# Attention's order of work in rounds, and expert outputs weighted before they are sent back

### Which function is being tuned?

```python
h = concat([patches @ W_tok, w_txt[x_txt]])            # (16, 164, 256)
n = layernorm(h)
q_lat = (n @ W_dq.T @ W_uq.T) per head @ k_eff          # latent attention, causal, 16 heads
att = softmax(causal(q_lat @ c_kv.T / 4))
h = h + (att @ c_kv) @ v_eff
n = layernorm(h); residual = h
xn = layernorm(n) * ln_gamma + ln_beta
abel_out = gelu(xn @ abel_w + abel_b)
topw, topi = top_k(xn @ moe_gate_w + moe_gate_b, 2); topw = softmax(topw)
eo_e = gelu(xn @ ew1[e] + eb1[e]) @ ew2[e] + eb2[e]     # for the two chosen experts
moe_out = sum(topw_e * eo_e)
for i in range(3): moe_out = moe_out @ expm(gens[i])
gate = sigmoid(concat([abel_out, moe_out]) @ gc_w + gc_b)
out = h + n + abel_out * (1 - gate) + moe_out * gate
```

### What was edited?

In attention the products of the neighbouring pairs get fixed places inside the rounds (before the transposes of texts, before those of patches, after the values); the second norm's dense product and choice of experts move from one pair later to two; the first and the last two pairs are unrolled; the copy of the normed rows goes from ScalarE to VectorE. The weights of a row's two experts are worked out with its slots and travel in its row, in columns D + 3 and D + 4. In the expert loop the output is weighted as it is evicted, with the weighted bias prepared by ScalarE, and eviction comes ahead of the index step. In the tail GpSimd adds the two outputs, and TensorE transposes one pair ahead.

```diff
 def pair_loop(eng, body):
-    body(0, 0, True, False)
-    with eng.Fori(0, (PAIRS - 2) // 2) as i: ...
-    body(PAIRS - 1, (PAIRS - 1) % 2, False, True)
+    body(0, 0, 0)
+    body(1, 1, 1)
+    with eng.Fori(0, (PAIRS - 4) // 2) as i: ...
+    body(PAIRS - 2, 0, PAIRS - 2)
+    body(PAIRS - 1, 1, PAIRS - 1)
 # TensorE, one round of attention (a = j + 1, c = j - 1, e = j - 2)
+def before_texts(j, k, par, at):      # k 0: turn_x(a), turn_xn(e); k 1: turn_y_texts
+    ...                               # k 2: heads_t(wuq); k 3: values(a)
+def before_patches(j, k, at):         # waits until those are copied out of banks 6 and 7
+    ...
+def after_values(j, k, par, at):      # k 0: abel_and_gate(e); k 1: latents(a), turn_y_patches
+    ...                               # k 2: heads_t(ket); last pair: horner(5), (4), (3)
 score(n, par, k, 0)
-if k == 1 and not first: turn_y(1 - par, TEXTS_45)
+if k == 0 and at > 1: ranks(j - 3, 0, RANKS, False)
 score(n, par, k, 1)
+before_texts(j, k, par, at)
 pe.wait_ge(s_probs, n)
-turn_probs(rp)                        # texts 0, patches 0, patches 1, texts 1
-weigh_values(q, 0, prev_par, pg); weigh_values(q + 1, 1, prev_par, pg)
-...                                   # k 0: turn_x(a), values(j); k 1: latents(a); k 2: heads_t x2
-...                                   # k 3: turn_xn(c), abel_and_gate(c)
+turn_texts(0, rp); turn_texts(1, rp)
+before_patches(j, k, at)
+turn_patches(0, rp); turn_patches(1, rp)
+weigh_values(q, prev_par, pg)
+after_values(j, k, par, at)
 # TensorE, behind the last pair
+horner(2, range(3), (5, 6, 7)); horner(1, range(3), (5, 6, 7))
 turn_xn(PAIRS - 1, ...); ...; abel_and_gate(PAIRS - 1, ...)
+pe.wait_ge(s_hr_ev, 3 * (TERMS - 1)); ranks(PAIRS - 1, 7, 0, True)
 ...
+pe.wait_ge(s_slots_ready, PAIRS)
 squarings = ...
 # ScalarE, one round: what stood between y_out and probs
-if k == 0: x_out(a); v_out(j, par)
-if k == 1: lat_out(a)
-if k == 2: q_out(a, 1 - par, 6); k_out(a, 1 - par, 0, 4)
-if k == 3: xn_out(c)
+# x_out, q_out, v_out go to the head of rounds 0, 2, 3; xn_out goes to VectorE
 probs(n, k % 2)
+if k == 1: lat_out(a)
+if k == 2: k_out(a, 1 - par, 0, 6)
 # VectorE, expert loop
 where_back:
+    dve.scalar_tensor_tensor(out=wrow[p][:], in0=second[p][:], scalar=tok[p][:, D + 4:D + 5],
+                             in1=tok[p][:, D + 3:D + 4], op0=ALU.mult, op1=ALU.add)
 down_out:
-    dve.tensor_tensor(eo[p], ps[:, 4 + p, 0:D], eb2[e], ALU.add)
+    dve.wait_ge(s_eb2w, t + 1)
+    dve.scalar_tensor_tensor(out=eo[p], in0=ps[:, 4 + p, 0:D], scalar=wrow[p][:, 0:1], in1=eb2w[p][:],
+                             op0=ALU.mult, op1=ALU.add)
 in the loop:
-    where_back(t + 2, p, 16 * i + 48)
-    down_out(t, p, 16 * i + 16)
+    down_out(t, p, 16 * i + 16)
+    where_back(t + 2, p, 16 * i + 48)
 # ScalarE, expert loop
 tokT_out(t + 2, p)
+bias(t, p)                            # eb2w[p] = eb2[e] * wrow[p]
 gelu(t + 1, 1 - p)
 # tail
-ACT weighted(j, p): moe[p] = G[:, 0:D] * wt1;  DVE mix(j, p): moe[p] += G[:, D:2 * D] * wt2
+POOL: moe[p] = G[:, 0:D] + G[:, D:2 * D], pair by pair, when the pair is loaded and moe[p] is transposed
-PE: for j: rotate(j)                  # transposes of j, then products of j
+PE: turn_moe(0); for j: turn_moe(j + 1); rotate(j)
```

More of the change, by code:

```diff
@@ L220, in early_fusion_program @@
         rowid = sb("rowid", [128, TILES])
-        gap, wt1, wt2, zab, zmo = (sb(n, [128, TILES]) for n in ("gap", "wt1", "wt2", "zab", "zmo"))
+        zab, zmo = (sb(n, [128, TILES]) for n in ("zab", "zmo"))
+        gap = sb("gap", [128, 2, 3])
+        share = sb("share", [128, 2, 3])
+        wrow = [sb(f"wrow{k}", [128, 1]) for k in range(2)]
+        eb2w = [sb(f"eb2w{k}", [128, D]) for k in range(2)]
         cnti = sb("cnti", [128, E], I32)
@@ L575, in _ @@
                     in_=eo[t % 2], in_offset=None).then_inc((s_back0, s_back1)[t % 2], 16)
+            for j in range(PAIRS):
+                p = j % 2
+                pool.wait_ge(s_pair_ld[j], 32)
+                if j > 1:
+                    pool.wait_ge(s_m_tr, j - 1)
+                pool.tensor_tensor(moe[p][:, 0:2, :], G[:, 3 * j:3 * j + 2, 0:D], G[:, 3 * j:3 * j + 2, D:2 * D], ALU.add)
+                pool.tensor_tensor(moe[p][0:PROWS, 2, :], G[0:PROWS, 3 * j + 2, 0:D], G[0:PROWS, 3 * j + 2, D:2 * D],
+                                   ALU.add).then_inc(s_mix, 1)
         @block.tensor
@@ L678, in turn_patches, with weigh_values @@
                 last.then_inc(s_pp_tr, 1)
[L680 to L704, removed]
+            def weigh_values(q, p, g):
+                for b in range(2):
+                    pe.wait_ge(s_pt_txt, q + 1 + b)
+                    for i in range(4):
+                        h = 4 * g + i
+                        if i == 3 and b == 1:
+                            pe.wait_ge(s_pt_patch, q + 2)
+                        text = b * NPATCH
+                        pe.matmul(ps[32 * i:32 * i + 32, 4 + b, text:text + NTXT], Vt[p][:, b, VW * h:VW * h + 32],
+                                  PTt[b][:, i, :], start=True, stop=False, skip_group_check=True)
+                for b in range(2):
+                    r = slice(64 * b, 64 * b + NPATCH)
+                    for i in range(4):
+                        h = 4 * g + i
+                        at = NPATCH * (1 - b)
+                        last = pe.matmul(ps[32 * i:32 * i + 32, 4 + b, 0:NQ], Vp[p][r, VW * h:VW * h + 32],
+                                         PTp[i // 2][r, i % 2, at:at + NQ], start=False, stop=True, skip_group_check=True)
+                    last.then_inc(s_pv, 1)
             def turn_y(p, tiles):
@@ L769, in horner, with turn_y_texts, turn_y_patches @@
                     product(bank, XT[:, g], EX[:, g], k == 1).then_inc(s_hr_mm, 1)
-            TEXTS_45 = ((0, 0, 4), (1, SECOND, 5))
-            PATCHES_4 = ((2, PATCHES_AT, 4),)
-            def round_(j, k, par, first, last):
-                n = 4 * j + k
-                a = j + 1
-                c = j - 1
-                no_prev = first and k == 0
+            def turn_y_texts(p, bank):
+                turn_y(p, ((0, 0, bank), (1, SECOND, bank + 1)))
+            def turn_y_patches(p, bank):
+                turn_y(p, ((2, PATCHES_AT, bank),))
@@ new lines, in before_texts @@
+            def before_texts(j, k, par, at):
+                n = 4 * j + k
+                a, c, e = j + 1, j - 1, j - 2
+                q = 2 * n - 2
+                last = at == LAST
+                if k == 0:
+                    if not last:
+                        if at == 0:
+                            pe.wait_ge(s_k0_cp, 1)
+                            pe.wait_ge(s_k1_cp, 1)
+                        turn_x(a)
+                    else:
+                        pe.wait_ge(s_x_scaled, 2)
+                        horner(5, (0, 1), (6, 7))
+                    if at > 1:
+                        pe.wait_ge(s_yt, q)
+                        turn_xn(e, par, 4)
+                if k == 1 and at:
+                    pe.wait_ge(s_yt, q)
+                    pe.wait_ge(s_ag_ev, e + 2)
+                    turn_y_texts(1 - par, 6)
+                if k == 2 and not last:
+                    pe.wait_ge(s_lat_cp, a + 1)
+                    heads_t(wuq, lat[:, 0, :], 6, s_q_mm)
+                if k == 2 and last:
+                    pe.wait_ge(s_hr_ev, 3)
+                    horner(4, (0, 1), (6, 7))
+                if k == 3 and not last:
+                    pe.wait_ge(s_k0_cp, a + 1)
+                    pe.wait_ge(s_k1_cp, a + 1)
+                    values(a, 6)
+                if k == 3 and last:
+                    pe.wait_ge(s_hr_ev, 6)
+                    horner(3, (0, 1), (6, 7))
@@ new lines, in before_patches @@
+            def before_patches(j, k, at):
+                a, c = j + 1, j - 1
+                last = at == LAST
+                if k == 0 and not last:
+                    pe.wait_ge(s_xT_cp, a + 1)
+                if k == 0 and last:
+                    pe.wait_ge(s_hr_ev, 2)
+                if k == 1 and at:
+                    pe.wait_ge(s_y_ev, 2 * c + 1)
+                if k == 2 and not last:
+                    pe.wait_ge(s_q_cp, a + 1)
+                if k == 2 and last:
+                    pe.wait_ge(s_hr_ev, 5)
+                if k == 3 and not last:
+                    pe.wait_ge(s_v_cp, a + 1)
+                if k == 3 and last:
+                    pe.wait_ge(s_hr_ev, 8)
@@ new lines, in after_values @@
+            def after_values(j, k, par, at):
+                n = 4 * j + k
+                a, c, e = j + 1, j - 1, j - 2
+                q = 2 * n - 2
+                last = at == LAST
+                if k == 0 and at == 0:
+                    pe.wait_ge(s_q_cp, 1)
+                    values(0, 4)
+                if k == 0 and at > 1:
+                    abel_and_gate(e, (6, 7, 4), q + 1)
+                if k == 1:
+                    if not last:
+                        pe.wait_ge(s_xT_cp, a + 1)
```

(154 more changed lines are left out.)

267 lines of the change are left out of this document (130 added, 137 removed).

### What did one profiled run look like?

The page is one execution under the profiler, slowest core; times in us unless marked ns, Lnnn a source line. Parts: engine busy times, 40 slices in busy tenths (PEclk is TensorE's granted clock), DMA queues, the critical chain, the costliest instruction groups (busy, mean ns, idle before and its releaser), DMA issues.

```text
span 691.6 us, 15594 instructions
## 1 busy us (share of the span) xinstructions
PE 597.2 (86%) x4988; PEld 470.3 (68%) x4994; DVE 371.4 (54%) x1039; ACT 296.8 (43%) x702; POOL 154.2 (22%) x171
## 2 busy tenths in 40 slices
PE   3688898888988888898998999999999999997575
PEld 2455665655656566565776777788999999996353
DVE  7647765694757659576656333222323323334386
ACT  1134655464544646455453311244444444443341
POOL 7400002024060411506041620012222222222000
PEclk9898999999999999999999999999999999999699
DMA  9849999001010000101000260036766667773932
GB/s 279 264 124 346 349 349 322 4 1 42 0 41 0 12 29 0 41 0 38 5 20 25 76 236 0 0 127 199 214 205 220 208 210 219 209 216 107 274 116 78
DMA packets 65773, 90.02 MB, mean 130 GB/s; under 512 B 5936, under 2 KB 46864, under 8 KB 65616
## 3 DMA queue, kind: packets, MB, share of 16 engines
q1 hardware_dynamic: 60368, 75.54, 35.8%
q0 software_dynamic: 5376, 14.11, 5.8%
HBM read 51.40 MB, written 38.22 MB: 130 GB/s over the span
## 4 chain that ended last, share of the span: by engine, by line
PE 41%; issue 25%; DVE 12%; POOL 9%; ACT 6%; DMA 3%; SPq 1%; DVEq 1%; POOLq 0%; ACTq 0%
PE ps L583 11%; PE ps L748 9%; POOL eod L573 7%; PE ps L666 3%; PE ps L696 3%; PE ps L624 3%; ACT arena L1017 3%; PE ps L701 3%; ACT arena L1057 2%; DMA arena<-in_patches 2%; DVE arena L1364 2%; POOL xrow L533 2%; PE ps L709 1%; POOL xrow L532 1%; PE ps L675 1%
## 5 line engine op out<-in xcount | busy, mean ns | idle before, releaser
L1017 ACT ACTIVATE arena<-ps 128x164 f32<-128x164 f32 (+4 forms) x320 | 146.7, 500 | 238.7 <-PE ps L666 66.1
L583 PE MATMUL ps<-arena 128*72 128x256 f32 (+5 forms) x264 | 77.0, 451 | 20.8 <-DMA arena<-in_patches 14.6
L942 PE MATMUL ps<-arena 128*128 128x128 f32 x768 | 93.8, 275 | 0.6 <-ACT arena L1017 0.6
L951 PE MATMUL ps<-arena 128*128 x384 | 91.0, 379 | 0.0
L942 PEld LDWEIGHTS ps<-arena 128*128 128x128 f32 x768 | 89.5, 192 | 0.9 <-ACT arena L1017 0.8
L573 POOL DMA_INDIRECT eod<-arena,backi x48 | 46.2, 963 | 188.0 <-DVE arena L1575 188.0
L1199 ACT ACTIVATE arena<-ps,eb1T 128x128 f32<-128x128 f32 x192 | 54.9, 368 | 70.3 <-PE ps L942 70.3
L583 PEld LDWEIGHTS ps<-arena 128*128 128x128 f32 (+1 forms) x264 | 49.2, 193 | 43.2 <-DMA arena<-in_patches 14.7
L748 PE MATMUL ps<-arena 128*128 128x256 f32 x304 | 69.9, 381 | 5.4 <-ACT arena L1017 4.9
L951 PEld LDWEIGHTS ps<-arena 128*128 128x128 f32 x384 | 69.1, 190 | 8.0
L1575 DVE TENSOR_TENSOR arena<-ps,arena 128x256 f32<-128x256 f32 x48 | 20.4, 425 | 99.4 <-PE ps L951 99.4
(11 more groups left out here) (194 smaller groups left out, 876.9 us busy)
## 6 DMA issues: line engine op xcount, KB each, us to landing
arena<-in_ew SPq DMA_DIRECT2D x56, 512.0 KB, 3.7
xg<-blank SPq DMA_DIRECT2D x21, 1088.0 KB, 12.9
arena<-xg SPq DMA_DIRECT2D x48, 136.0 KB, 2.9
arena<-eod SPq DMA_DIRECT2D x8, 512.0 KB
out<-arena SPq DMA_DIRECT2D x16, 128.0 KB
arena<-in_patches SPq DMA_DIRECT2D x1, 1296.0 KB
arena<-eod SPq DMA_DIRECT2D x8, 144.0 KB
arena<-in_eb SPq DMA_DIRECT2D x1, 1024.0 KB, 8.8
```

What stands on the lines that cost most here:

```text
L583: last = pe.matmul(o, a, b, start=(n == 0), stop=(n == len(pairs) - 1))
L942: last = pe.matmul(ps[:, 1 + p, m * 128:(m + 1) * 128], w1[p][:, k, m * 128:(m + 1) * 128], tokT[p][:, k, :], start=(k == 0), stop=(k == 1))
L951: last = pe.matmul(ps[:, 4 + p, 0:D], hidT[p][:, k, :], w, start=(k == 0), stop=(k == 3))
L1017: return act.activation(o, i_, ACT.Copy)
```

### How long did it take before?

| | |
|---|---|
| median of 3 runs | 692.61 us (692.33 to 695.95) |
| profiled execution, its own time | 693.5 us |
| its span | 691.6 us |
| TensorE (PE) busy | 597.2 us, 86% |
| VectorE busy | 371.4 us, 54% |
| ScalarE busy | 296.8 us, 43% |
| GpSimd busy | 154.2 us, 22% |
| load of a token tile (136 KB), issue to landing | 2.1 / 2.9 / 4.6 us (least, median, most) |
| load of an expert's first weights (512 KB), issue to landing | 3.7 us, median |

### What did the forecast say?

The prediction took TensorE as nearly the limit in attention and the limit in the expert loop, with a VectorE-and-transposes cycle in the tail. Sum: 692.6 - 19 + 4 + 7 - 7 = 678 us, range 664 to 695.

### Did it help?

The kernel now needs 1.8% more time.

The changed kernel takes 705.39 us (median of 4 runs, 704.18 to 705.89) where the kernel before takes 692.47 us: a ratio of 1.0176, 95% interval 1.0139 to 1.0213. It is slower by 12.9 us. The profiled execution took 705.89 us, with a span of 704.1 us, and TensorE's mean granted clock fell from 0.967 to 0.928.

The account below looks back on a forecast made before the run.

Parts of the forecast that it names:

- about half the gap back, 2.7 us on each of seven pairs, minus 19 us: Attention: of about 5 us of TensorE waits per pair of sequences, the new order wins back about half, minus 19 us.
- ScalarE took its exponential late: Attention: TensorE's waits come from ScalarE evicting a next-pair product before the exponential that the next transposes need.
- plus 4 us for TensorE's wait for the last choice of experts: Behind attention: TensorE waits for the last pair's choice of experts, formerly under the last Horner step; plus 4 us.
- The expert loop, plus 7 us: Expert loop: token load waits for an index step behind the eviction; tile late by 0.15 us on 46 tiles.
- The tail, minus 7 us: Tail: mix to GpSimd, transposes a pair ahead, minus 6 us; minus 1 us at the start, two steps becoming one.
- The step that it would then be TensorE's, 3.7 us a pair: Tail: a pair's cycle of 4.6 us through VectorE's sums, mix and transposes becomes about 3.7 us of TensorE's work.
- The other side: Whole kernel: late token load at full cost and attention's waits only moving give about 700 us; slower by over 0.5%: 0.14.
- the late token tile at its full cost, 20 us: Expert loop, in the slower case: the late token load costs the full 0.45 us a tile, 20 us.
- attention's waits only moved, for some 5 us: Attention, in the slower case: the waits only move instead of shrinking, for some 5 us.

### Why was the prediction wrong?

The forecast was 678 us with a range of 664 to 695 us, faster with a chance of 0.76. The kernel takes 705.39 us, slower. The stages of the two traces say where: attention up to the last pair gained nothing, the stretch from there to the expert loop lost 9.2 us, the loop lost 9.7 us, and the tail gained 6.5 us. Against the forecast's terms, attention is off by its 19 us, the stretch behind it by 5.2 us, the loop by 2.7 us and the tail by 0.5 us, which make up the 27.4 us that lie between 678 and 705.39 us.

**Main cause: one wait in attention.** In the changed order TensorE computes an earlier pair's ranks (the number of each row among the rows of its expert) between the two halves of the scores at the start of each pair. The ranks need VectorE's choice of experts, which stands at the very end of the round before; the scores and transposes that VectorE needs next stand behind the ranks. So the two engines wait in turn, TensorE 2.56 us for the counts and then VectorE 4.6 us for the transposes, and the clock is granted at half from within that wait on. With the ranks alone moved behind the scores and transposes the kernel took 677.71 us, 27.7 us less (0.982 of the kernel before), and a middle pair 35.3 us instead of 41.1 us.

**The step that failed: about half the gap back, 2.7 us on each of seven pairs, minus 19 us.** Attention up to the last pair gained nothing (327.4 us in both). At the third pair's first maximum, before the wait first stands, the changed kernel was 7.1 us ahead (118.9 against 126.0 us); the later pairs gave that back. The step took TensorE's waits before, 5 us a pair, as what the order could win, and did not ask which waits the new order makes: it never followed, instruction by instruction, what stands ahead of each wait on TensorE and on VectorE in round 0. The reason behind it, that ScalarE took its exponential late, was sound in part. Of TensorE's 5.6 us of waits in a middle pair before, this row (engine and line, releaser: us in total, times, longest) is the exponential's share:

```profile
PE ps L666 <- ACT arena L1058: 1.8, 2, 1.4
```

In the changed kernel no wait of a middle pair ends with it. With the ranks moved, a pair is 5.2 us shorter than the 40.5 us before: its waits shrink by 2.25 us, near the 2.7 us forecast, and its busy time by 2.95 us, in part because the clock stands at 1.00 instead of 0.96. That this kernel comes to the forecast's 678 us is luck: attention then wins 29 us where 19 were forecast, and the routing and the loop still lose more than forecast.

**The clock was left out.** The prediction had no term for it. In the changed kernel it stood at 0.87 over a middle pair, against 0.96 before. With five products that nobody reads put into the wait, the clock stayed at 1.00, a middle pair took 37.9 us instead of 41.1 us, and the kernel took 692.97 us, 12.4 us less than the changed kernel, though nothing else in the program was changed. The wait in this loop thus cost twice: itself and the slower work behind it. The Trainium skill, TensorE: Matmul & The Clock Gate, section "HAM oscillation — how this bites in real kernels", says that waits inside a loop can throw the clock back to half in every turn, and that regrouping the loop's work cures it. This trace agrees, with 0.87 in the pair and 1.00 once the order was mended, though the wait here, 2.56 us, is shorter than those of the page's example.

**The step behind attention, plus 4 us for TensorE's wait for the last choice of experts, was mis-sized: it is 9.2 us, 20.0 us lost less 10.8 us won.** The prediction saw one pair's routing (choice of experts, ranks and what they need) lose its cover. It overlooked that the change leaves two pairs' routing behind attention, and that Horner's step 3, too, which had covered the chain, was moved ahead of it. Horner's last result is out 10.8 us earlier, and the first eviction of the expert loop is 9.3 us later. In the trace the chain that ended last goes through VectorE and TensorE in turn:

```profile
383.76 1.63 DVE gap L1457
...
385.85 0.61 DVE chosen L1461
...
387.60 0.18 DVE counts L1468
...
387.91 0.37 PE ps L729 x2
...
389.77 0.76 DVE arena L1440
...
390.67 5.11 PE ps L601 x12
...
395.80 1.12 DVE pre_all L1446 x3
...
399.12 0.18 DVE counts L1468
...
399.43 0.59 PE ps L729 x2
...
401.28 2.67 PE ps L772 x12
...
404.62 3.78 PE ps L764 x8
```

The first choice of experts (L1457 to L1468), ranks, copy (L1440), the dense product (L601) at half clock in 5.1 us, the second choice, its ranks, and the transposes at half clock follow each other with hardly any other work of TensorE beside them until the first squaring product (L764) at 404.6 us; in the 21 us from 384 us on TensorE is busy for 11.6 us. With step 3 put back behind attention and step 1 behind the dense product, the trace gains 5.8 us in these stages; the kernel took 701.79 us, 3.6 us less, which is not clear of the runs' noise.

**The expert loop, plus 7 us, was right in its mechanism and a little small: plus 9.7 us.** The forecast said that the token tile would come some tenths late because its load is released behind the eviction. In the changed kernel 44 token loads wait for the index step, 55.1 us in all, and the loop takes 0.2 us more a tile. With the index step put ahead of the eviction again, two loads waited for it, the loop returned to 177.1 us from 186.9 us, and the kernel took 693.85 us.

**The tail, minus 7 us, was right: minus 6.5 us.** The step that it would then be TensorE's, 3.7 us a pair, was not quite: TensorE's transposes start 3.2 us apart where it has no wait, and the pairs begin 3.5 us apart on average (2.7 to 4.8 us), in part because VectorE waits three times for stores of the result to free its buffers, 3.8 us in all.

**The other side.** The prediction named a way to a slower kernel: the late token tile at its full cost, 20 us, and attention's waits only moved, for some 5 us. It gave about 700 us for it; read as 5 us of gain in attention, its own terms make 705 us (692.6 - 5 + 4 + 20 - 7). That this is the measured time is luck. The waits in attention did only move, though for no gain at all, but the late tile cost 9.7 us and not 20, and the routing cost 9.2 us and not 4. A slower kernel was given a chance of 0.14.

With the three edits together (ranks behind the scores and transposes, index step ahead of the eviction, Horner's steps 3 and 1 behind attention) the kernel took 664.57 us, 0.9618 of the kernel before. What stays open is the rest of the chain behind attention: against the kernel before, 3.4 us with Horner's steps put back alone and 6.4 us with all three edits.

### What carries over to other kernels?

When work of neighbouring steps is interleaved in engines that run in order, write down for each engine what stands ahead of each wait, and put a product that depends on another engine's last result behind everything that this engine needs next: 27.7 us hung on one line's place. Work moved ahead of a serial chain is won only if something else is left to cover the chain. And price a wait on TensorE in a loop at its length plus the work behind it at half clock; here the second part, 3.2 us, was no smaller than the first, 2.6 us.

### What did the runs show of the hardware that was not expected?

The clock fell after short waits. The longest idle stretch of TensorE in a middle pair of the changed kernel was 2.56 us, from 232.9 to 235.4 us, and within it the clock fell to 1.2 GHz, for some 10 us; five products that nobody reads in its place kept it at 2.4 GHz, and so did the order in which the longest idle stretch was 0.9 us.

Small VectorE operations took many times their time beside GpSimd. In the timeline of the changed kernel behind attention:

```profile
381.95 1.54 POOL L539 TENSOR_TENSOR xrow<-arena,gam 128x768 f32<-128x768 f32 x1 [5.37 <-DVE arena L1434]
...
381.98 1.53 DVE L1453 TENSOR_TENSOR counts<-counts 128x8 f32<-128x8 f32 x1
...
383.57 1.80 POOL L540 TENSOR_TENSOR xrow<-xrow,bet 128x768 f32<-128x768 f32 x1
...
383.76 1.63 DVE L1457 TENSOR_TENSOR gap<-best 128x3 f32<-128x3 f32 x1
...
397.57 0.16 DVE L1457 TENSOR_TENSOR gap<-best 128x3 f32<-128x3 f32 x1
```

The addition of 128x8 (L1453), 0.17 us in all eight turns before the change, takes 1.53 us and ends as GpSimd's product (L539) ends; the subtraction of 128x3 (L1457) takes 1.63 us under GpSimd's next operation (L540) and 0.16 us when GpSimd computes nothing, at 397.57 us. The Trainium skill, SBUF — State Buffer, section "SBUF: two separate sides", says that VectorE and GpSimd have one pair of ports in common, held by one of them for a whole instruction, and that VectorE needs it for an operation with two inputs in SBUF. Both operations have two such inputs, and this trace agrees, as the ends fall within 0.02 us of GpSimd's. The change brought the two engines together there: the choice of experts now runs while GpSimd finishes the next pair's rows, and those two operations alone lost 2.8 us of the chain.

A 128x128 by 128x256 product in 32 bits took 0.44 us of TensorE's time at whole clock: it is listed as two matrix instructions, whose starts lie 0.22 us apart. Ten such products, put into the wait, were expected to take 2.4 us, as if each were one instruction, and took 4.4 us.
